# Two graph layers: node tiles finished beside the edges of later chunks

### What does this kernel compute?

```python
f0, f1 = x0 @ Wl1_0 * a * inv8, ...               # node table: per-node linear maps
sc = ...                                          # self-connection: x0 @ Wsc0, x1 @ Wsc1
h = silu(edge_scalars @ (Wfc1 / sqrt(FC_IN)))     # per-edge weights by a small network
w = h @ (Wfc2 / sqrt(FC_H))
e0, e1 = f0[edge_src], f1[edge_src]               # gather of the source's row
mid0 = w0 * e0 * sh0
mid1 = w3 * einsum('eum,em->eu', e1, sh1) / sqrt(3.0)
mid2 = w1[:, :, None] * e0[:, :, None] * sh1[:, None, :]
mid3 = w2[:, :, None] * e1 * sh0[:, :, None]
n0, n1, n2, n3 = (segment_sum(v, edge_dst) / cnt for v in (mid0, mid1, mid2, mid3))
alpha = scal @ Wa * a * inv96                     # scal = [n0, n1], vec = [n2, n3]
conv = [scal @ Wl2_s, einsum('num,uv->nvm', vec, Wl2_v)] * a * inv96
x = layernorm(x + sc + alpha * conv)
```

### What was edited?

- The steps of a node tile (load, stage, convolution, gate, mix, square root, normalization; in layer 0 transposition, maps, residual and the clearing of `acc`) are spread over the steps of the edge loop on each engine. A loop body has 8 chunks and one node tile, 24 chunks behind the first edge of the tile. The last two tiles come at the end of the loop and after it.
- Node-tile stores are issued by ScalarE, all loads by SyncE; `acc` is cleared by ScalarE instead of GpSimd.
- The opening stage makes the table alone; the self-connection of layer 0 is made by TensorE with the node tile, which loads `x` and its transposed form then.
- A layer has 403 chunks instead of 404, and 49 node tiles are worked on instead of 52. The first matmul of the weights has one PSUM bank instead of two.
- The branch for outside edges stands once, behind both layers, and also counts edges that would come after their node tile.

```diff
-SLOTS = 4
+SLOTS = 1
+RING = 4
...
+QUAD_SLOTS = 3
...
+BODY = 8
+HEAD = 5 * BODY
+BEHIND = 3
...
+    head = min(HEAD, C // BODY * BODY)
+    n_bodies = (C - head) // BODY
+    base = [BODY * (n + BEHIND) for n in range(NT - 2)]
+    base += [max(base[-1] + 6, C - 5), max(base[-1] + 11, C)]
+    assert head + BODY * n_bodies <= base[NT - 2] + 4
+    LOAD, STAGE, CONV, GATE, MIX, ROOT, RECIP, NORM = 4, 4, 5, 5, 6, 7, 7, 8
+    TRANS, COPY, MAPS, OUT, RESID, CLEAR = 9, 10, 11, 12, 12, 13
+    STORE = (17, 10)
+    STORE_RESID = 13
+    ADDED = BODY * BEHIND - 1
+    def added_before(n):
+        return min(BODY * n + ADDED, C) if n < NT - 1 else C
+    n_bounds = C - (ADDED - BODY)
...
-        quad_row = rows[:, 0:2, :, :]
-        x_row = sb("x_row", [P, 4, FEAT])
-        maps = sb("maps", [P, 4, 2, FEAT])
-        res_out = sb("res_out", [P, 4, FEAT])
-        res_in = sb("res_in", [P, 4, FEAT])
+        quad_prod = prod[:, :, :, :].rearrange("p k t n -> p (k t n)").rearrange("p (k s e) -> p k s e", k=2, s=2)
+        quad_t = [quad_prod[:, 0, :, :], quad_prod[:, 1, :, :], hidden[:, :, :]]
...
-        hid_ps, w_ps, win_ps = bank[0:2], bank[2:6], bank[6:8]
-        conv_ps, trans_ps, map_ps = bank[0:2] + bank[6:8], bank[2:4], bank[4:6]
+        hid_ps, w_ps, win_ps = bank[0], bank[2:6], bank[6:8]
+        node_ps = [bank[1], bank[0]]
...
+        def over_steps(eng, step, last):
+            def at_step(s):
+                def tile(off):
+                    for n in range(NT):
+                        if base[n] + off == s:
+                            return n
+                    return None
+                return tile
+            for s in range(head):
+                step(s, s % BODY, at_step(s))
+            if n_bodies:
+                with eng.Fori(0, n_bodies) as i:
+                    for k in range(BODY):
+                        def tile(off, k=k):
+                            if (k - off) % BODY:
+                                return None
+                            return i + ((head + k - off) // BODY - BEHIND)
+                        step(i * BODY + (head + k), k, tile)
+            for s in range(head + BODY * n_bodies, last + 1):
+                step(s, s % BODY, at_step(s))
...
+            def load_quad(q):
+                if q >= QUAD_SLOTS:
+                    sp.wait_ge(table_mm, 4 * (q - QUAD_SLOTS + 1))
+                e = quad_tiles(q) * P
+                sp.dma_start(quad_t[q % QUAD_SLOTS][0:VEC * MUL1, :, 0:e], d["xt"][:, :, bass.ds(q * QUAD, e)]
+                             ).then_inc(quad_in[q % QUAD_SLOTS], 16)
+            def store_quad(q):
+                n = quad_tiles(q)
+                sp.wait_ge(pair_dve, pairs_by(0, q))
+                sp.wait_ge(pair_act, pairs_by(1, q))
+                sp.dma_start(d["table0"][bass.ds(q * QUAD, n * P), :].rearrange("(t p) f -> p t f", p=P),
+                             rows[:, q % RING, 0:n, :]).then_inc(table0_stored[q % RING], 16)
...
+            def load_node(l, n):
+                b, at = buf(n), bass.ds(held(sp, n * P), P)
+                if reached(last_user(l, n), 1):
+                    sp.wait_ge(mixed_ready, last_user(l, n))
+                    sp.sem_inc(turn["sp"])
+                if l == 0:
+                    sp.dma_start(x_in_t[0:VEC * MUL1, b, :, :], d["xt"][:, :, at]).then_inc(node_in[b], 16)
+                    sp.dma_start(x_in[:, b, :], d["x"][at, :]).then_inc(node_in[b], 16)
+                else:
+                    sp.dma_start(x_in[:, b, :], d["resid1"][at, :]).then_inc(node_in[b], 16)
...
+            for q in range(min(QUAD_SLOTS, n_quads)):
+                load_quad(q)
+            sp.wait_ge(attr_zeroed, 1)
+            first_early = max(0, n_quads - 9)
+            for q in range(n_quads):
+                if q + QUAD_SLOTS < n_quads:
+                    load_quad(q + QUAD_SLOTS)
+                store_quad(q)
+                if 0 <= q - first_early < RING:
+                    load_edges(0, q - first_early, q - first_early)
...
+                def step(c, k, tile):
+                    if in_range(c, C) and reached(c, early if l == 0 else RING):
+                        load_edges(l, c, k)
+                    if tile(LOAD) is not None:
+                        if l == 1 and isinstance(c, int) and tile(LOAD) == 0:
+                            sp.wait_ge(res_stored[0], 16 * (NT - 1))
+                            sp.wait_ge(res_stored[1], 16)
+                        load_node(l, tile(LOAD))
+                    if l == 0 and isinstance(c, int) and tile(STORE[0] - 1) == NT - 1:
+                        for e in range(RING):
+                            load_edges(1, e, e)
+                over_steps(sp, step, base[NT - 1] + (STORE[0] if l == 0 else LOAD))
...
+            over_steps(pool, lambda c, k, tile: gather(0, c, k), C - 1)
+            pool.wait_ge(tab_stored[0], 16 * (NT - 1))
+            pool.wait_ge(tab_stored[1], 16)
+            over_steps(pool, lambda c, k, tile: gather(1, c, k), C - 1)
...
+            def stage(l, n):
+                b, number = buf(n), tile_no(l, n)
+                act.wait_ge(acc_added, l * C + (added_before(n) if isinstance(n, int) else n * BODY + ADDED))
+                if reached(last_user(l, n), 1):
+                    act.wait_ge(conv_done, last_user(l, n))
+                act.sem_inc(turn["act"])
+                take_sums(n, b).then_inc(sums_staged, 1)
+            def clear(n):
+                at = bass.ds(held(act, n * P), P)
+                act.wait_ge(sums_staged, n + 1)
+                act.sem_inc(turn["act"])
+                nc.scalar.copy(acc[:, :, at], zeros[:, :].unsqueeze(1).broadcast_to([P, BLOCKS, P])
+                               ).then_inc(acc_cleared, 1)
...
+            def store_table(n):
+                b, at = buf(n), bass.ds(held(act, n * P), P)
+                act.wait_ge(maps_ready, n + 1)
+                act.sem_inc(turn["act"])
+                act.dma_start(d["table1"][at, :], maps[:, b, 0, :]).then_inc(tab_stored[b], 16)
...
+            for l in range(2):
+                def step(c, k, tile):
+                    if in_range(c, C):
+                        hidden_act(l, c, k)
+                    if l == 0 and tile(COPY) is not None:
+                        copy_xt(tile(COPY))
+                    if l == 0 and tile(OUT) is not None:
+                        maps_out(tile(OUT))
+                        store_table(tile(OUT))
+                    if tile(STAGE) is not None:
+                        stage(l, tile(STAGE))
+                    if tile(ROOT) is not None:
+                        deviation(l, tile(ROOT))
+                    if l == 0 and tile(CLEAR) is not None:
+                        clear(tile(CLEAR))
+                    if l == 0 and tile(STORE_RESID) is not None:
+                        store_resid(tile(STORE_RESID))
+                    if l == 1 and tile(STORE[1]) is not None:
+                        store_out(tile(STORE[1]))
+                over_steps(act, step, base[NT - 1] + (CLEAR if l == 0 else STORE[1]))
...
+            def add_base(n, b):
+                return nc.vector.scalar_tensor_tensor(
+                    out=base_row[:, b, :], in0=node_ps[b][:, SC_AT:SC_AT + FEAT], scalar=node_a[:, bass.ds(held(dve, n), 1)],
+                    in1=x_in[:, b, :], op0=ALU.mult, op1=ALU.add)
...
+            def gate_first(l, n):
+                b = buf(n)
+                dve.wait_ge(conv_done, tile_no(l, n) + 1)
+                if reached(last_user(l, n), 1):
+                    dve.wait_ge(normed, last_user(l, n))
+                dve.sem_inc(turn["dve"])
+                if l == 0:
+                    at_least_one(b).then_inc(count1_made, 1)
+                    dve.wait_ge(node_in[b], node_loads(l, n))
                     dve.sem_inc(turn["dve"])
...
+                    add_base(n, b).then_inc(base_made, 1)
...
+                def step(c, k, tile):
+                    if l == 0 and tile(RESID) is not None:
+                        resid(tile(RESID))
+                    if tile(NORM) is not None:
+                        norm(l, tile(NORM))
+                    if tile(MIX) is not None:
+                        mix_in(l, tile(MIX))
+                    if in_range(c - 3, C):
+                        add_sums(l, c - 3, k - 3)
+                    if tile(MIX) is not None:
+                        stats_in(l, tile(MIX))
+                    if tile(GATE) is not None:
+                        gate_first(l, tile(GATE))
+                    if in_range(c, C):
                         windows(l, c, k)
...
+                    if tile(MIX) is not None:
+                        aggregate(l, tile(MIX))
+                    if l == 0 and tile(GATE) is not None:
+                        gate_second(tile(GATE))
+                    if in_range(c, C):
+                        products(l, c, k, 0)
+                    if l == 0 and tile(GATE) is not None:
```

(223 more changed lines are left out.)

916 lines of the change are left out of this document (462 added, 454 removed).

### Where does the old version spend its time?

One profiled execution on the slowest core, in us unless ns is written; L12 is line 12 of the kernel. 1 busy time (PEld: TensorE's weight loads), 2 busy tenths in 40 slices (PEclk: granted clock), 3 DMA queues, 4 the chain that ended last, 5 costly groups with the idle time before them and its releaser, 6 DMA issues.

```text
span 4355.4 us, 101906 instructions
## 1 busy us (share of the span) xinstructions
PE 3666.3 (84%) x23978; PEld 2887.2 (66%) x23978; DVE 3478.8 (80%) x12587; ACT 553.1 (13%) x1227; POOL 3131.0 (72%) x3323
## 2 busy tenths in 40 slices
PE   5888888888888888888888888888888888888887
PEld 4666666666666666666776766666666666666667
DVE  3888888888888888888778888888888888888887
ACT  2000000000000000000341111111111111111114
POOL 4777777777777777777447777777777777777771
PEclk7999999999999999999989999999999999999999
DMA  7333333333333333333333333333333333333333
GB/s 189 75 74 74 74 74 75 74 74 74 74 74 74 74 74 74 75 74 74 77 95 72 72 72 72 72 72 72 72 72 72 72 72 72 72 72 72 72 72 94
DMA packets 476118, 335.80 MB, mean 77 GB/s; under 512 B 299595, under 2 KB 417626, under 8 KB 476096
## 3 DMA queue, kind: packets, MB, share of 16 engines
q0 software_dynamic: 156256, 266.34, 26.3%
q1 hardware_dynamic: 319840, 69.22, 7.9%
HBM read 313.90 MB, written 21.30 MB: 77 GB/s over the span
## 4 chain that ended last, share of the span: by engine, by line
POOL 26%; issue 16%; DVE 3%; DMA 3%; PE 3%; DVEq 0%; POOLq 0%; ACT 0%; ACTq 0%; SPq 0%
POOL rows L389 26%; DMA rows<-table,src 3%; PE bank L779 1%; DVE hot L577 1%; PE bank L854 1%; DVE sh_dot L588 1%; PE bank L780 0%; PE bank L851 0%; DVE prod L619 0%; PE bank L852 0%; DVE prod L623 0%; DVE prod L615 0%; DVE x_row L697 0%; DVEq L649 0%; POOLq L191 0%
## 5 line engine op out<-in xcount | busy, mean ns | idle before, releaser
L389 POOL DMA_INDIRECT rows<-table,src x3232 | 3058.4, 946 | 1048.8 <-issue 961.6
L827 PE MATMUL bank<-hot,prod 128*128 128x96 f32 x6464 | 1403.6, 299 | 612.2 <-DVE acc L643 608.8
L827 PEld LDWEIGHTS bank<-hot,prod 128*128 128x128 f32 x6464 | 986.2, 192 | 965.2 <-DVE prod L623 629.7
L829 PE MATMUL bank<-hot,prod 128*128 128x48 f32 x6464 | 1123.8, 256 | 0.0
L829 PEld LDWEIGHTS bank<-hot,prod 128*128 128x128 f32 x6464 | 985.4, 193 | 0.0
L583 DVE TENSOR_TENSOR sh_vec<-rows,sph 128x384 f32<-128x384 f32 x808 | 451.6, 559 | 557.4 <-DMA rows<-table,src 557.3
L451 ACT ACTIVATE hidden<-bank 128x256 f32<-128x256 f32 (+1 forms) x808 | 395.9, 490 | 3628.4 <-PE bank L792 3628.4
L615 DVE TENSOR_TENSOR prod<-bank,rows 128x256 f32<-128x256 f32 x1616 | 677.1, 419 | 114.8 <-PE bank L805 3.5
L792 PE MATMUL bank<-attr,fc1w 128*128 128x256 f32 (+1 forms) x1616 | 740.4, 541 | 8.5 <-DVE convw L558 4.3
L809 PEld LDWEIGHTS bank<-fc2w,hidden 100*128 100x128 f32 x3232 | 566.0, 195 | 213.1 <-issue 211.7
L805 PE MATMUL bank<-fc2w,hidden 128*128 128x384 f32 x1616 | 614.5, 505 | 1.0 <-ACT hidden L451 1.0
(11 more groups left out here) (93 smaller groups left out, 1462.1 us busy)
## 6 DMA issues: line engine op xcount, KB each, us to landing
rows<-table,src POOLq DMA_INDIRECT x3232
attr<-in_attr SPq DMA_DIRECT2D x404, 32.0 KB
src<-in_src SPq DMA_DIRECT2D x808, 2.0 KB
sph<-in_sph SPq DMA_DIRECT2D x808, 8.0 KB
table<-maps SPq DMA_DIRECT2D x52, 160.0 KB, 2.0
resid<-res_out SPq DMA_DIRECT2D x52, 160.0 KB, 2.0
res_in<-resid SPq DMA_DIRECT2D x52, 160.0 KB, 2.3
attr<-in_attr SPq DMA_DIRECT2D x404, 20.0 KB
```

Source lines behind the costliest of these rows:

```text
L389: return nc.gpsimd.indirect_dma_start(out=rows[:, k, t, :], out_offset=None, in_=d[f"table{l}"], in_offset=bass.IndirectOffsetOnAxis(ap=sr ...
L827: mm(ps[:, 0:AB_COLS], p[:, 0:C_AT], h[:, 0:SPH, :].rearrange("p b w -> p (b w)"), start=(t == 0), stop=last, skip_group_check=True)
L829: done = mm(ps[:, AB_COLS:COUNT_COLS], p[:, C_AT:PROD], h[:, 0:SPH + 1:SPH, :], start=False, stop=last, skip_group_check=True)
```

### What were the times without the change?

| what | value |
|---|---|
| time, median of 3 runs | 4354.8 us (4354.56 to 4355.71) |
| the profiled execution: time, span | 4357.23 us, 4355.4 us |
| TensorE, VectorE, GpSimd, ScalarE busy | 84%, 80%, 72%, 13% |
| mean granted TensorE clock | 0.973 of full speed |
| HBM read, written | 313.90 MB, 21.30 MB |
| chain that ended last, by engine | GpSimd 26%, issue 16%, VectorE 3%, DMA 3%, TensorE 3% |

### What did the forecast say?

GpSimd's gathers were taken to pace the edge loops: opening 52, layer 0 gathers 2015, middle 33, layer 1 gathers 2015 and end 25 us sum to 4140 us, range 4110 to 4200 us.

### What happened to the run time?

The kernel now needs 3.8% less time.

The changed kernel takes 4190.09 us (median of 4 runs, 4185.92 to 4191.74) against 4354.68 us: a ratio of 0.962, 95% interval 0.9604 to 0.9637. Its profiled execution took 4189.72 us, with a span of 4187.8 us.

The account below looks back on a forecast made before the run.

Parts of the forecast that it names:

- That VectorE and TensorE have room for it: Edge loops: 8 chunks (40 us) leave VectorE 7 and TensorE 6 us free; a node tile needs an estimated 3 us.
- The way to the slower side: Both edge loops: in-order waits make VectorE pace at 5.3 us a chunk, kernel near 4,390 us; slower by over 0.2%: 0.03.
- What stays exposed: Stretches without gathers: 33 us left between the layers, 25 us behind the last gather, including the final check.
- The first gather at 52 us: Opening: two of four streams dropped, remaining 8 MB takes 38 us at 211 GB/s, GpSimd clears and sets up for 40 us.
- the wrong limit: Opening stage: its remaining 8 MB of transfers at 211 GB/s takes 38 us.
- If the gather cadence holds: Edge loops: condition that gathers stay 1.25 us apart, 403 x 4 of them making 2015 us a layer.
- The sum: Whole kernel: 52 + 2015 + 33 + 2015 + 25 = 4140 us.

### Why was the prediction right?

**The main cause.** The node stages stopped being stretches of their own. GpSimd's gathers, 1.25 us apart, set the pace of both edge loops before and after, and the node tiles' work on TensorE, VectorE and ScalarE went into those engines' free time there. The stretch between the two layers' gathers fell from 135.9 to 25.4 us, the one behind the last gather from 85.2 to 18.2 us: 177.5 us, more than the whole gain of 167.6 us of span. The opening, which moves fewer bytes, gave 13.6 us more, and the gathers, though a chunk fewer in each layer, took 23.4 us longer. With the node tiles of layer 1 alone put back behind that layer's edges, the kernel took 4345.5 us instead of 4190.1. This shows that the edges hide the tiles and not what hiding them is worth, for the tiles were slower there, 3.5 us each with TensorE granted 0.52 of full speed, than in the kernel before, whose whole end took 85.2 us. With the stores of the node tiles issued from SyncE again instead of ScalarE, it took 4187.5 us, so the choice of queue, though part of the change, isn't the cause.

**That VectorE and TensorE have room for it: right.** The prediction estimated 3 us of work a tile on either engine against 7 and 6 us free. VectorE and TensorE went from 82 and 85% busy to 87 and 93% in layer 0's loop, and the gathers' idle time stayed "issue". From 500 to 1500 us they were 86 and 91% busy, which makes about 2.0 and 2.8 us more a tile (an estimate, with TensorE's part in it that comes from the granted clock, 0.95 there instead of 0.98). The way to the slower side, VectorE pacing the loop at 5.3 us a chunk, didn't come about: a chunk took 5.06 us in layer 0 and 5.03 us in layer 1. Its sum was a little high, too: 806 chunks at 5.3 us and the 110 us around them make 4382 us, not 4390.

**What stays exposed: right, somewhat less.** For the middle 33 us were read off the kernel before (its last gather to its first clear, and its last clear to the next gather), and 25 for the end; 25.4 and 18.2 came.

**The first gather at 52 us: the term that was off most, at 78 us.** It was sized by bytes over transfer rate (8 MB at 211 GB/s, 38 us; the page's sizes make 8.8 MB) and by GpSimd's 40 us of setting up, each for itself. But GpSimd's setting up met VectorE's work: the scaling of the table's weights began at 11.44 us, GpSimd's 21 us clearing at 11.48 us, and the scaling ended only with the clearing, at 32.6 us, before which TensorE couldn't begin the table. In the kernel before, the scaling was done at 7.3 us, TensorE had begun the table at 13.8 us, and the clearing came at 22.8 us. With GpSimd made to wait for the scaling, the scaling took 0.2 us, the first gather came at 64 us, and the kernel took 4172.1 us. Nor did the transfers set the table's pace any more. From 35 to 75 us TensorE was busy for 39.8 of 40 us and the DMA engines for 69% at 188 GB/s, while in the kernel before TensorE had waited 30 us for loads in this stage. TensorE's matmuls of the table take 42 us; that the 38 us of the wrong limit come close to it is luck.

**"If the gather cadence holds": it gave way by 1%.** 1612 gathers at 1.25 us make 2015 us a layer, 2038 and 2028 were measured, 36 us together. GpSimd's pause between two gathers stayed 0.30 us; single gathers were longer. A node tile's steps make VectorE late in a few chunks of its loop body, so that one of the chunk's two multiplications with both inputs in SBUF is already running when a gather starts. The gather is then longer by what is left of that instruction, less 0.13 us, in all 160 cases in which the multiplication had begun over 0.022 us earlier and had over 0.16 us to go; these make 34 us. With layer 1's tiles put behind its edges, that layer's longer gathers fell from 59 to 4. In the kernel before, with three spare reductions (1.4 us) on VectorE in every fourth chunk and no transfer added, the mean gather rose from 946 to 956 ns and the kernel from 4355.8 to 4386.9 us; with two (1.1 us), which the slack took up, the mean gather stayed at 946 ns. So neither VectorE's load as such nor the node tiles' transfers lengthen the gathers, but where in a gather's period VectorE's two-input instructions fall.

**The sum.** The two misses, 26 and 36 us, less 14 us that the middle and the end came out shorter, make the 48 us between the predicted 4140 and the 4187.8 us of the span. The mechanism was right; the range, which ended at 4200 us, was wide enough for two misses that no term had allowed for, with 10 us to spare.

### What carries over to other kernels?

Work that stands in a stretch of its own is worth most of its length when it can go beside a loop that another engine paces (here 177.5 of 221 us); read the loop's pacing engine from "issue" with no waits, and the free time of the others from a window of that loop. Then look for what the moved work pushes: even when it fits in the free time, it shifts its engine's other instructions against the pacing engine's. And when a stage loses some of its transfers, look again for what limits it; here it became TensorE. VectorE and GpSimd in particular aren't independent when their instructions overlap, so order a long GpSimd clearing behind the short VectorE work that others wait for.

### What did the runs show of the hardware?

- A gather's issue on GpSimd was lengthened by VectorE multiplications with two SBUF inputs that had begun over 0.022 us before it and had over 0.16 us to go (160 of 160), never by a reduction with one (0 of 590). Not the whole overlap counts: 0.127 us of it (standard deviation 0.002 us) cost nothing.
- Where the multiplication had begun at most 0.022 us before the gather (21 cases), the gather kept its 0.945 us and the multiplication took 0.60 us instead of 0.55.
- During GpSimd's clearing of `acc`, VectorE's TENSOR_SCALAR and CAST on SBUF were held for 15 to 21 us, while its MEMSETs (0.48 us) and its multiplications out of PSUM (0.49 us) went on as usual.
- 49 clearings back to back held VectorE as one does: a conversion that met them after 5.7 us waited for the remaining 17.2 us.
